# Sorting a graph's edges into finer buckets in a four-layer graph network

## The diff under test

Edges are sorted into 100 buckets, a window of 128 heads by a quarter of the tails (782). A window begins at a multiple of 128 slots, buckets within a window follow without padding. TensorE works out each edge's position: products with a band give the number of each bucket's edges in every column, and a second set of products gives the positions, which VectorE copies where the bucket matches; the two halves of the columns are placed one after the other. The table in HBM is in slot order now. The count goes through 368 groups of three chunks of 128 slots; a group belongs to one bucket, and its one-hot rows of tails are 782 wide. The head and tail columns for it are picked out by products with one-hot rows. The split reads the quarters of a window and the one before it. A hop has 208 steps of 512 slots, each of four sub-slots of 128 that may belong to different windows: each has its own left table, exponential and state, and every state is stored.

```diff
 J = S // P
-NST = (E + W + W * (S - 1)) // S
...
+SCAT_COLS = 13
+Q = 4
+QC = -(-N // Q)
+NC = Q * QC
+QH = QC // 2
+NB = W * Q
+SUB = 1
+SG = SUB * P
+HS = J // SUB
+NT = -(-(E + W * (SG - 1) + W - 1) // SG // HS)
+NCK = NT * J
+NU = NT * HS
+NBK = -(-NCK // P)
+JC = 3
+NR = 4
+NG = (-(-(E + W * (P - 1)) // P) + (Q - 1) * W + (JC - 1) * NB) // JC
+NG = -(-NG // NR) * NR
+NI = NG * JC
+RI = NI // NR
+HALF = EC // 2
+SPARE = -(-EC // P) * P
...
             pool.wait_ge(empties_out, 16)
-
-            def scatter(t, b, kk):
-                pool.wait_ge(staged, (t + 1) * 2)
+            for r in range(rounds):
+                if r == 0 or r * SCAT_COLS == HALF:
+                    pool.wait_ge(half_ready, 1 if r == 0 else 2)
+                if r >= 2:
+                    pool.wait_ge(scattered[r % 2], 16 * SCAT_COLS * (r // 2))
                 pool.sem_inc(issue_step, 1)
...
+                for j in range(r * SCAT_COLS, (r + 1) * SCAT_COLS):
+                    pool.indirect_dma_start(d.slots, bass.IndirectOffsetOnAxis(ap=pos_i[:, j:j + 1], axis=0),
+                                            rec[:, j, :].bitcast(I32), None).then_inc(scattered[r % 2], 16)
+            for b in range(2):
+                pool.wait_ge(scattered[b], 16 * SCAT_COLS * ((rounds + 1 - b) // 2))
...
+            for b in range(NB):
+                pe.wait_ge(mask_ready, b + 1)
+                for h, at in enumerate(halves):
+                    mm = nc.tensor.matmul(hist_ps[0:NB, h, 0:HALF], band[:, NB - 1 - b:2 * NB - 1 - b], mask[b % 4][:, at],
+                                          start=(b == 0), stop=(b == NB - 1))
+                mm.then_inc(mask_used, 1)
...
+            pe.wait_ge(digits_ready, 3)
+            for h, at in enumerate(halves):
+                for b in range(NB):
+                    i = h * NB + b
+                    pe.wait_ge(part_ready, i + 1)
+                    if i >= 4:
+                        pe.wait_ge(placed, i - 3)
+                    ps = place_ps[i % 4][:, 0:HALF]
+                    nc.tensor.matmul(ps, trib[:, :], part[i % 4][:, :], start=True, stop=False)
+                    for g in range(3):
+                        mm = nc.tensor.matmul(ps, bc(k.identb[0:NB, b:b + 1], [NB, P]), digit[g][:, at], start=False, stop=(g == 2))
+                    mm.then_inc(place_ready, 1)
...
+            for b in range(NB):
+                if b >= 4:
+                    dve.wait_ge(mask_used, b - 3)
+                nc.vector.tensor_scalar(mask[b % 4][:, :], key[:, :], float(b), None, ALU.is_equal).then_inc(mask_ready, 1)
...
+            def place(i):
+                at = halves[i // NB]
+                dve.wait_ge(place_ready, i + 1)
+                if i:
+                    dve.wait_ge(placed, i)
+                nc.vector.copy_predicated(pos[:, at], part[i % 4][:, :].bitcast(mybir.dt.int16), place_ps[i % 4][:, 0:HALF]).then_inc(placed, 1)
+
+            for h, at in enumerate(halves):
+                for b in range(NB):
+                    i = h * NB + b
+                    if i >= 4:
+                        dve.wait_ge(placed, i - 3)
+                    nc.vector.tensor_scalar(part[i % 4][:, :], key[:, at], float(b), None, ALU.is_equal).then_inc(part_ready, 1)
+                    if b >= 2:
+                        place(i - 2)
+                place(h * NB + NB - 2)
+                place(h * NB + NB - 1)
...
             def step(t, b, kk):
-                w = pool.value_load(k.window_of[0:1, bass.ds(t, 1)], min_val=0, max_val=W)
-                last = pool.value_load(k.last_of[0:1, bass.ds(t, 1)], min_val=0, max_val=1)
-                pool.wait_ge(copied, (t + 1) * NCH)
+                to = pool.value_load(k.bucket_of[0:1, bass.ds(t, 1)], min_val=0, max_val=NB - 1)
+                last = pool.value_load(k.ends_bucket[0:1, bass.ds(t, 1)], min_val=0, max_val=1)
+                pool.wait_ge(copied, (t + 1) * 2)
                 pool.sem_inc(k.issue, 1)
...
+                pool.dma_start(d.cum[1:NB + 1, :, :][bass.ds(to, 1), :, :].rearrange("s p f -> p (s f)"), cum[b][:, :], cond=last).then_inc(cum_out[b], 16)
+            ring(pool, NG, 4, step)
+            for b in range(4):
+                pool.wait_ge(cum_out[b], 16 * (NG // 4))
...
             def step(t, b, kk):
                 if used(kk):
-                    dve.wait_ge(counted, (t - 1) * NCH)
-                for j in range(J):
-                    nc.vector.tensor_scalar(head_hot[b][:, j, :], k.node[:, :], rec[:, bass.ds(t * J + j, 1), 0], None,
+                    dve.wait_ge(counted, (t - 1) * 2)
+                nc.vector.tensor_tensor(head_hot[b][:, :, :], bc(k.node[:, None, :], [P, JC, P]),
+                                        bc(heads[:, bass.ds(t * JC, JC), None], [P, JC, P]), ALU.is_equal).then_inc(hot_ready, 1)
+                for j in range(JC):
+                    nc.vector.tensor_scalar(tail_hot[b][:, j, :], tail[:, :], tails[:, bass.ds(t * JC + j, 1)], None,
                                             ALU.is_equal).then_inc(hot_ready, 1)
...
+            ring(dve, NG, 2, step)
...
             def step(t, b, kk):
-                pe.wait_ge(hot_ready, (t + 1) * 2 * J)
-                for c in range(NCH):
+                pe.wait_ge(hot_ready, (t + 1) * (1 + JC))
+                for c in range(2):
                     if used(kk) or b:
-                        pe.wait_ge(copied, (t - 1) * NCH + c + 1)
-                    for j in range(J):
-                        mm = nc.tensor.matmul(acc[:, c, 0:CCH], head_hot[b][:, j, :], tail_hot[b][:, j, c * CCH:(c + 1) * CCH],
+                        pe.wait_ge(copied, (t - 1) * 2 + c + 1)
+                    for j in range(JC):
+                        mm = nc.tensor.matmul(acc[:, c, 0:QH], head_hot[b][:, j, :], tail_hot[b][:, j, c * QH:(c + 1) * QH],
                                               start=False, stop=False, skip_group_check=True)
                     mm.then_inc(counted, 1)
-            ring(pe, NST, 2, step)
+            ring(pe, NG, 2, step)
 
         @block.scalar
         def _(act):
+            for r in range(NR):
+                act.wait_ge(picked, 2 * r + 1)
+                nc.scalar.copy(heads[:, r * RI:(r + 1) * RI], pick_ps[2 * (r % 2)][:, 0:RI]).then_inc(heads_ready, 1)
+
             def step(t, b, kk):
                 if used(kk):
                     act.wait_ge(cum_out[b], kk * 16)
...
+                for c in range(2):
+                    act.wait_ge(counted, t * 2 + c + 1)
+                    nc.scalar.copy(cum[b][:, c * QH:(c + 1) * QH], acc[:, c, 0:QH]).then_inc(copied, 1)
+            ring(act, NG, 4, step)
...
-                sp.dma_start(cum[b][:, :], d.cum[bass.ds(t, 1), :, :].rearrange("s p f -> p (s f)")).then_inc(cum_in[b], 16)
+                    sp.wait_ge(cnt_ready, t - B + 1)
+                sp.dma_start(cum[b][:, :].rearrange("p (s f) -> p s f", f=QC),
+                             d.cum[bass.ds(t * Q, Q + 1), :, :].rearrange("s p f -> p s f")).then_inc(cum_in[b], 16)
...
+    SUMS = 2 if HS <= 2 else 1
...
-                w = sp.value_load(k.window_of[0:1, bass.ds(s.t, 1)], min_val=0, max_val=W)
-                sp.dma_start(left[b][:, :], d.left[bass.ds(w, 1), :, :].rearrange("s p f -> p (s f)")).then_inc(loads_in[b], 16)
+                for u in range(HS):
+                    w = sp.value_load(k.window_of[0:1, bass.ds(s.t * HS + u, 1)], min_val=0, max_val=W)
+                    sp.dma_start(left[b][:, u, :], d.left[bass.ds(w, 1), :, :].rearrange("s p f -> p (s f)")).then_inc(loads_in[b], 16)
 
             def store(s):
...
+                sp.wait_ge(state_ready, (s.t + 1) * HS)
+                sp.dma_start(d.state[bass.ds(s.t * HS, HS), :, :].rearrange("u p f -> p u f"),
+                             state[s.slot(3)][:, :, :]).then_inc(state_out[s.slot(3)], 16)
...
             def messages(s):
                 pe.wait_ge(exT_ready, s.t + 1)
-                since(pe, state_ready, s, 2)
+                since(pe, state_ready, s, SUMS, HS)
                 for j in range(J):
-                    mm = nc.tensor.matmul(ps_sum[s.slot(2)][:, 0:MW], exT[s.slot(2)][:, j * P:(j + 1) * P],
-                                          rt[s.slot(6)][:, j, :], start=(j == 0), stop=(j == J - 1))
+                    u = j // SUB
+                    mm = nc.tensor.matmul(ps_sum[s.slot(SUMS)][:, u // 2, (u % 2) * MW:(u % 2 + 1) * MW],
+                                          exT[s.slot(2)][:, j * P:(j + 1) * P], rt[s.slot(6)][:, j, :],
+                                          start=(j % SUB == 0), stop=(j % SUB == SUB - 1))
                 mm.then_inc(messages_summed, 1)
 
             def logits(s):
                 pe.wait_ge(right_ready, s.t + 1)
                 since(pe, ex_ready, s, 2)
                 ps = ps_logit[s.slot(2)]
-                nc.tensor.matmul(ps[:, :], left[s.slot(6)][:, :], right[s.slot(2)][:, :], start=True, stop=False,
```

(140 more changed lines are left out.)

530 lines of the change are left out of this document (314 added, 216 removed).

## What the kernel has to compute

```python
for _ in range(N_HOPS):                  # 3 hops; head = src, tail = dst
    h = agg[head]
    t = agg[tail]
    left = h @ q_w
    right = jnp.tanh(rel * t @ k_w)      # rel = edge_emb[edge_type]
    att = jnp.sum(left * right, axis=1)
    seg_max = jax.ops.segment_max(att, head, num_segments=n)
    e = jnp.exp(att - seg_max[head])
    seg_sum = jax.ops.segment_sum(e, head, num_segments=n)
    w = e / seg_sum[head]
    msg = w[:, None] * rel * t
    summed = jax.ops.segment_sum(msg, head, num_segments=n)
    cnt = jax.ops.segment_sum(jnp.ones_like(att), head, num_segments=n)
    agg = summed / jnp.maximum(cnt, 1.0)[:, None]
    norm = jnp.linalg.norm(agg, axis=1, keepdims=True)
    agg = agg / jnp.maximum(norm, 1e-12)
    out = out + agg + entity_emb
```

## The kernel as it stood

| | before |
|---|---|
| median time of three runs | 8527.55 us |
| profiled execution's own span | 8524.3 us |
| PE busy | 5731.5 us (67%) |
| VectorE (DVE) busy | 4677.2 us (55%) |
| ScalarE (ACT) busy | 3400.7 us (40%) |
| GpSimd (POOL) busy | 3541.5 us (42%) |
| DMA moved | 772.98 MB, mean 91 GB/s |

### One profiled run, no edit

How to read it: one execution, slowest core, us unless ns; L and a number is a source line. 1 busy time by engine, 2 the same in 40 slices (tenths; PEclk the granted TensorE clock), 3 DMA queues, 4 the chain that set the end, 5 groups by cost and what they waited for, 6 DMA issues and landing times. The chain is left out here.

```text
span 8524.3 us, 133453 instructions
## 1 busy us (share of the span) xinstructions
PE 5731.5 (67%) x33484; PEld 3665.6 (43%) x33484; DVE 4677.2 (55%) x9333; ACT 3400.7 (40%) x6055; POOL 3541.5 (42%) x3832
## 2 busy tenths in 40 slices
PE   0000029999963306876789688888688888788886
PEld 0000015555543102333344366666466666566664
DVE  7000028888864699988200255555455555555555
ACT  0000017777742326876000144444344444344443
POOL 3777750000011000000000277777477776677774
PEclk9999999999986658999899899999899999899998
DMA  0000000000059331111577433343433334443334
GB/s 15 2 2 2 2 10 38 30 38 30 36 219 364 108 114 58 63 63 54 200 254 260 146 93 92 91 92 91 83 93 92 91 91 79 99 91 92 91 92 70
DMA packets 441867, 772.98 MB, mean 91 GB/s; under 512 B 101698, under 2 KB 354860, under 8 KB 415804
## 3 DMA queue, kind: packets, MB, share of 16 engines
q1 hardware_dynamic: 311612, 471.40, 17.9%
q0 software_dynamic: 130176, 300.65, 14.0%
HBM read 619.45 MB, written 513.98 MB: 133 GB/s over the span
## 5 line engine op out<-in xcount | busy, mean ns | idle before, releaser
L1442 POOL DMA_INDIRECT hop_tail_rows<-nodes,hop_tail_at x2712 | 2625.7, 968 | 3060.9 <-DVE hop_tail_at L1602 2242.9
L1577 DVE TENSOR_TENSOR hop_rt<-hop_tail_rows,hop_ps_rel 128x512 f32<-128x512 f32 x678 | 466.3, 688 | 1403.9 <-DMA hop_tail_rows<-nodes,hop_tail_at 1365.1
L447 PE MATMUL count_acc<-count_tail_hot,count_head_hot 128*128 128x391 bf16 x7232 | 1204.4, 330 | 9.5 <-DVE count_tail_hot L430 9.5
L1517 ACT COPY hop_rtT<-hop_ps_rtT 128x512 f32<-128x512 f32 x678 | 396.9, 585 | 1654.9 <-PE hop_ps_rtT L1452 1649.5
L459 ACT COPY count_cum<-count_acc 128x391 f32<-128x391 f32 x1808 | 870.1, 486 | 345.9 <-PE count_acc L447 316.1
L447 PEld LDWEIGHTS count_acc<-count_tail_hot,count_head_hot 128*128 128x128 bf16 x7232 | 705.3, 98 | 508.9 <-DVE count_tail_hot L430 10.2
L287 POOL DMA_INDIRECT slots<-sort_st_rec,sort_st_pos x806 | 780.0, 968 | 249.5 <-issue 249.5
L1481 PEld LDWEIGHTS hop_ps_sum<-hop_rt,hop_exT 128*128 128x128 f32 x5424 | 726.8, 194 | 347.1 <-issue 209.8
L430 DVE TENSOR_SCALAR count_tail_hot<-count_tail,count_rec 128x3128 bf16<-128x3128 f16 x904 | 872.3, 1028 | 0.0
L438 PE MATMUL count_acc<-all_zerosb 128*128 128x391 bf16 x8 | 2.8, 528 | 1161.0 <-PEq L212 1161.0
L1475 PE MATMUL hop_ps_right<-hop_rtT,graph_kw 128*128 128x512 f32 x1356 | 778.4, 657 | 1.1 <-ACT hop_rtT L1517 0.9
(11 more groups left out here) (272 smaller groups left out, 9393.0 us busy)
## 6 DMA issues: line engine op xcount, KB each, us to landing
cum<-count_cum POOLq DMA_DIRECT2D x226, 1564.0 KB
agg_cnt<-cnt SPq DMA_DIRECT2D x75, 1562.5 KB, 8.1
hop_kinds<-type_rows SPq DMA_DIRECT2D x678, 128.0 KB
state<-hop_state SPq DMA_DIRECT2D x678, 64.5 KB
hop_tail_rows<-nodes,hop_tail_at POOLq DMA_INDIRECT x2712
hop_left<-left SPq DMA_DIRECT2D x678, 64.0 KB
cntT<-split_cntT POOLq DMA_DIRECT2D x25, 1600.0 KB, 34.6
split_cum<-cum SPq DMA_DIRECT2D x25, 1564.0 KB
```

The lines of the kernel that those rows point to most:

```text
L447: mm = nc.tensor.matmul(acc[:, c, 0:CCH], head_hot[b][:, j, :], tail_hot[b][:, j, c * CCH:(c + 1) * CCH], start=False, stop=False, skip_gr ...
L1442: pool.indirect_dma_start(tail_rows[b][:, j, :], None, table_rows, bass.IndirectOffsetOnAxis(ap=tail_at[b][:, j:j + 1], axis=0)).then_inc( ...
```

## On the chip

The kernel now needs 0.93% more time.

The changed kernel takes 8606.99 us (median of four runs, 8604.0 to 8608.75) beside 8526.52 us before: a ratio of 1.0093, 95% interval 1.0076 to 1.0111. It is slower by nearly one per cent.

A forecast was written before the change was run, and what follows sets the result against it. It took TensorE to bound the count and GpSimd's gathers the hops, with 806 scatters in the sort: 8528 - 548 - 25 + 35 - 273 + 30 + 30 = 7777 us, predicted 7780 us, range 7600 to 8010.

The forecast's parts named there:

- the one on the hops: Hop steps: the gathers were expected to remain the limit at 5.05 us a step, with a loss of 30 us.
- The rival that the prediction named: Hop step stretched from 5.05 to 6.4 us by doubled DMA traffic and the single message buffer, about 8600 us; slower: 0.02.
- Saved in the hops: Three hops: 208 steps for 226, 54 fewer in all, 273 us saved at 5.05 us a step.
- Count: Count stage: 368 groups need a quarter of the columns, VectorE limits at 1.65 us each; 548 us saved.
- Sort: Sort stage: the scatters stay 806 and of the same length but begin earlier, 25 us saved.
- Split: Splitting the counts: DMA engines already at 0.91, a quarter more is read, 35 us lost.
- The loads at the hops' end: At each hop's end: 25 loads, together with the table reloads, cost 30 us.

## Review

### Why the prediction was wrong

It forecast 7780 us and the kernel took 8607 us, beside 8527 us before. The step that failed is the one on the hops: that the gathers would remain the limit at 5.05 us a step, with 30 us lost to added stores and loads. It looked at VectorE's four state updates and at the DMA traffic, and left SyncE's queue out of the sum. The profile counts no busy time for an engine that only issues DMAs.

The main cause of the measured outcome is that queue. With slots aligned to 128 a hop step loads four left tables, and each load has its table number read into a register of SyncE first. A load with its read occupies the queue for 1.17 us, so one step's issues fill about 6.2 us, where the step of the kernel before took 5.14 us. The state's store stands behind the loads in the same queue, is issued late, and VectorE waits for its buffer (863.9 us in the trace, none before); TensorE waits for VectorE, and GpSimd for VectorE. Over the first hop the step went from 5.14 to 6.32 us, and the hops went from 3680.2 to 4218.2 us. With the register reads and the addresses made from them taken out, and the same four loads of the same size kept, the kernel took 7878.13 us beside 8534.2 us before, and a load stood 0.47 us from the next; with the four loads made one of the same bytes, 7891.92 us beside 8556.4 us. Both of these kernels load the tables of fixed windows: they time the chain and do not compute the graph's logits.

The rival that the prediction named, "the doubled DMA traffic and the single message buffer" that stretch the step to 6.4 us and the kernel to about 8600 us, had the size of the outcome right and its cause mostly wrong. With one load in place of four the DMA engines were busier than in the changed kernel (0.81 for 0.64), the single message buffer was still there, and the step was 5.15 us. With all issues kept, but 64 KB of left tables and states moved in a step in place of 514 KB and the rest of them constant, the step was still 5.91 us. So traffic added 0.41 us to a step that the full queue set, about a third of the growth, and with the queue relieved the step was that of the kernel before to 0.01 us.

The Trainium skill, page "DMA: Bandwidth & Descriptors", section "Issuing engines are not separate DMA queues", says that issuing from several engines saves only the sequencer's time for it, "usually small relative to the DMA itself". In this kernel it was not small: a left load with its register read held SyncE for 1.17 us, and loads of about the same size, those of the states at a hop's end, took 1.8 us to land. One step's chain of such issues was longer than the step of the kernel before, and the measurement decides.

The other terms:
- Saved in the hops, forecast 273 us less 60 us of losses, so 213 us: near it once the queue is relieved. With one left load the hops took 7890.3 - 4384.3 = 3506.0 us, 174 us under the 3680.2 us of before.
- Count, forecast 548 us saved: 415.4 us. VectorE's work was sized well (three one-hot rows in 1.09 us, the head mask 0.56 us), but a group took 2.08 us for 1.65 us. Eight buffers in place of four for the running count gave only 0.10 us back. GpSimd reads two registers a group, 0.29 us each, for a store that is mostly skipped, and with the arithmetic around them its stores stand 1.78 us apart and more, without a wait in between. The trace shows this chain full; no run took the reads out. The term was mis-sized by the same oversight.
- Sort, forecast 25 us saved: 48.3 us, as the first scatter began at 143.0 us for 189.6 us.
- Split, forecast 35 us lost: 3.8 us for it and all layers up to the hops together.
- The loads at the hops' end, forecast 30 us with the table reloads: about 62 us for the 25 loads alone, read with a register each.

The sum of the misses in us: hops 538 + 213 = 751 too low, count 133 too low, sort 23 and split with the layers 31 too high, 830 in all, which is, but for rounding, the distance from the forecast -751 to the measured +78.

### What to carry to other kernels

Before cutting a tile finer, write down for each queue, and not only for each engine, what one step issues: every DMA and every table number that is read for it. A queue that only issues DMAs shows no busy time in a profile, so look for its waits; when a queue that used to wait has no waits left, as here, suspect it of being the limit and test that. Of the kernels here that compute the graph's result, the one with slots aligned to 256 was the fastest, 8016.16 us (0.9371 of the kernel before): with two left loads a step SyncE waits again, and with four it does not.

### What the runs showed of the hardware

- A left load of 64 KB by SyncE, with its table number read from SBUF into a register first, stands 1.17 us from the next; the same load with a constant number 0.47 us. The difference of 0.70 us is twice the 0.33 us that the issue itself shows in the record. The read itself is 0.27 us of it; the rest is register arithmetic and gaps, and none of it counts as busy.
- The DMA engines at a mean busy share of 0.81 and 180 GB/s did not slow a step that waits for gathers of 512 B rows: 5.15 us over the first hop, beside 5.14 us in the kernel before, at a share of 0.39.
- A conditional store of GpSimd that is skipped has a record of 0.04 us, but with two register reads for the next store 1.85 us pass to that one. Each read has a record of 0.29 us.
